# Row tiles of a two-layer graph kernel: TensorE transposes replaced by DMA transposes of f16 parts

**Profiler page.** The page is one execution under the profiler, slowest core; times in us unless marked ns, Lnnn a source line. Parts: engine busy times, 40 slices in busy tenths (PEclk is TensorE's granted clock), DMA queues, the critical chain, the costliest instruction groups (busy, mean ns, idle before and its releaser), DMA issues.

```text
span 361.2 us, 7984 instructions
## 1 busy us (share of the span) xinstructions
PE 341.7 (95%) x2780; PEld 272.8 (76%) x2780; DVE 250.6 (69%) x608; ACT 189.1 (52%) x306; POOL 60.2 (17%) x94
## 2 busy tenths in 40 slices
PE   0969998999999999999999999999999999999994
PEld 0858887998999999975876777677767776776683
DVE  3798898888887789555567557755765576558543
ACT  1647898888888884344442334343334433343350
POOL 1582333222222221120000000000000000000001
PEclk9999999999999999999999999999999999999998
DMA  7943354333333333003321331234123402340000
GB/s 232 383 186 117 125 178 166 118 118 116 116 116 116 116 116 118 0 0 118 117 70 65 131 131 47 84 131 131 32 99 131 131 15 116 131 131 15 13 6 29
DMA packets 10577, 38.89 MB, mean 108 GB/s; under 512 B 1216, under 2 KB 6208, under 8 KB 6720
## 3 DMA queue, kind: packets, MB, share of 16 engines
q1 hardware_dynamic: 10560, 38.67, 30.7%
HBM read 36.57 MB, written 2.10 MB: 107 GB/s over the span
## 4 chain that ended last, share of the span: by engine, by line
issue 56%; PE 32%; DVE 5%; ACT 2%; DMA 2%; POOL 1%; SPq 1%; POOLq 0%; DVEq 0%; ACTq 0%
PE ps_o L373 19%; PE ps_s L366 7%; PE ps_t L400 2%; PE ps_t L407 2%; DVE inc L797 2%; DMA bk_s<-in_bk 2%; DVE inc L707 2%; ACT mask L561 1%; PE ps_t L343 1%; PE ps_t L385 1%; POOL rstd L288 1%; DVE t_lo L717 1%; ACT t_hi L567 1%; DVE mask L786 1%; ACT sign L555 1%
## 5 line engine op out<-in xcount | busy, mean ns | idle before, releaser
L373 PE MATMUL ps_o<-v_split,t_hi 128*128 128x256 f16 x512 | 84.7, 273 | 0.0
L373 PE MATMUL ps_o<-x_split,t_hi 128*128 128x256 f16 x480 | 81.7, 273 | 0.2
L567 ACT CAST t_hi<-ps_t 128x512 f16<-128x512 f32 x60 | 35.1, 586 | 87.7 <-PE ps_t L366 87.7
L373 PE MATMUL ps_o<-v_split,t_lo 128*128 128x256 f16 x256 | 69.8, 273 | 0.0
L373 PE MATMUL ps_o<-x_split,t_lo 128*128 128x256 f16 x240 | 65.4, 273 | 0.0
L717 DVE TENSOR_TENSOR t_lo<-ps_s,t_hi 128x512 f16<-128x512 f32 x68 | 45.9, 685 | 19.6 <-ACT t_hi L567 19.5
L288 POOL TENSOR_TENSOR rstd<-var_eps,minus_half 128x1 f32<-128x1 f32 x32 | 20.7, 647 | 222.4 <-DVE var_eps L732 222.4
L373 PEld LDWEIGHTS ps_o<-v_split,t_hi 128*128 128x128 f16 x512 | 50.1, 98 | 5.6
L373 PEld LDWEIGHTS ps_o<-x_split,t_hi 128*128 128x128 f16 x480 | 46.3, 98 | 6.1 <-DVE t_lo L717 0.8
L483 PE MATMUL ps_s<-xt_hi,yt_hi 128*128 128x512 f16 x128 | 48.5, 379 | 0.0
L483 PE MATMUL ps_s<-xt_lo,yt_hi 128*128 128x512 f16 x128 | 48.5, 379 | 0.0
(11 more groups left out here) (90 smaller groups left out, 455.9 us busy)
## 6 DMA issues: line engine op xcount, KB each, us to landing
adj_s<-in_adj SPq DMA_DIRECT2D x30, 1024.0 KB, 5.1
adj_s<-in_adj SPq DMA_DIRECT2D x4, 512.0 KB, 6.7
xs<-in_x SPq DMA_DIRECT2D x4, 512.0 KB, 8.1
out<-out_t SPq DMA_DIRECT2D x16, 128.0 KB, 4.9
wq_s<-in_wq SPq DMA_DIRECT2D x1, 256.0 KB, 5.5
wk_s<-in_wk SPq DMA_DIRECT2D x1, 256.0 KB, 5.5
wv_s<-in_wv_t SPq DMA_DIRECT2D x1, 256.0 KB, 9.5
bv_s<-in_bv SPq DMA_DIRECT2D x1, 128.0 KB, 9.6
```

The lines of the kernel that those rows point to most:

```text
L373: last = nc.tensor.matmul(ps_o[b][:, 0:D], left[:, j, :], right[:, j, c:c + D], start=(j == 0 and a == 0), stop=(j == NT - 1 and a == 2))
L567: nc.scalar.copy(t_hi[b][:, g * LANES:(g + 1) * LANES, :], bank[:, :]).then_inc(hi_done, 1)
```

**Timings so far.**

- time, median of 3 (lowest to highest): 363.14 us (362.79 to 363.56)
- span of the profiled execution: 361.2 us
- PE (TensorE) busy: 341.7 us, 95%
- DVE (VectorE) busy: 250.6 us, 69%
- ACT (ScalarE) busy: 189.1 us, 52%
- POOL (GpSimd) busy: 60.2 us, 17%
- granted TensorE clock: full from the first slice to the last but one
- DMA: 38.89 MB, mean 108 GB/s

**Reference program.**

```python
def layer0(x, adj):
    head = (adj > 0).astype(f32)
    head = head / max(sqrt(sum(head * head, axis=-1)), 1e-12)
    inc = adj + head
    return (inc @ x) / sum(inc, axis=-1)

def layer1(x, adj, Wq, bq, Wk, bk, Wv, bv):
    q, k, v = x @ Wq.T + bq, x @ Wk.T + bk, x @ Wv.T + bv
    a = q @ k.T / sqrt(256) + adj + adj
    return softmax(a, axis=-1) @ v

x = layernorm(x + layer0(x, adj))
x = layernorm(x + layer1(x, adj, Wq, bq, Wk, bk, Wv, bv))
```

**Change tried.** The row tile is split into its f16 parts while it still lies in rows: ScalarE writes `row_hi` (128x2048) with one instruction and VectorE `row_lo` with one. SyncE then issues two DMA transposes per row tile, from `row_hi` to `t_hi` and from `row_lo` to `t_lo`, on the same queue as loads and stores. The TensorE transposes of `inc` and `prob` and their passage through PSUM are gone, 16 blocks for each of 32 tiles; the small transposes of the new `x` remain. `inc` has one buffer in place of two, and `prob` has two in place of one. In layer 2 the product of a tile comes two steps after its scores, not one. The value products (6 matmuls of 258 columns per tile) leave layer 1's steps and stand between the score chunks of tiles 1 and 2 of layer 2. The small split of `x` moves from GpSimd to VectorE, and the prologues and the orders of all engines are rewritten.

```diff
-        prob = adj_s[:, RING - 1, :]
         sign = sb("sign", [P, N], BF16)
-        mask = sb("mask", [P, N], BF16)
-        inc = [sb(f"inc{i}", [P, N]) for i in range(2)]
+        mask = [sb(f"mask{i}", [P, N], BF16) for i in range(2)]
+        inc = sb("inc", [P, N])
+        prob = [adj_s[:, RING - 1, :], inc[:, :]]
+        row_hi = [sb(f"row_hi{i}", [P, N], F16) for i in range(2)]
+        row_lo = [sb(f"row_lo{i}", [P, N], F16) for i in range(2)]
...
+            def turn_hi(m):
+
+                b = m % 2
+                if m >= 2:
+                    sp.wait_ge(prod_done, m - 1)
+                sp.wait_ge(row_hi_done, m + 1)
+                sp.dma_start_transpose(t_hi[b][:, :, :], row_hi[b][:, :]).then_inc(turned_hi[b], 16)
+
+            def turn_lo(m):
+
+                b = m % 2
+                sp.wait_ge(row_lo_done, m + 1)
+                sp.dma_start_transpose(t_lo[b][:, :, :], row_lo[b][:, :]).then_inc(turned_lo[b], 16)
...
+            for n in range(NT):
+                if n + RING < NT:
+                    load_adj1(n + RING)
+                elif n + RING < NT + 2:
+                    load_adj2(n + RING - NT)
+                turn_hi(n)
+                turn_lo(n)
+            for t in range(NT + 3):
+                if 1 <= t <= NT:
+                    turn_hi(NT + t - 1)
+                    turn_lo(NT + t - 1)
+                if t >= 3:
+                    store_out(t - 3)
+                if t + 2 < NT:
+                    load_adj2(t + 2)
...
+            def layer1_step(s, b, y=True):
+
+                pe.wait_ge(turned_hi[1 - b], turned_count(s - 1, 1 - b))
+                pe.wait_ge(turned_lo[1 - b], turned_count(s - 1, 1 - b))
+                if not isinstance(s, int) or s >= 3:
+                    pe.wait_ge(z_done, s - 2)
                 for g in range(NG):
-
-                    pe.wait_ge(lo_done, t * NG + (g + 1 - NG))
-                    if prod:
-                        if g == 0:
-                            pe.wait_ge(z_done, t - 2)
-                        product_group(1 - b, g, x_split)
-                        if g == 0 and late_xt:
-                            x1_transpose(t - 3, 1 - b, first=(late_xt == "first"))
-                        if g == vy:
-                            v_y_product(t - 3, first=(late_xt == "first"))
-                    if trans:
-                        for i in trans[g]:
-                            if i == 0:
-                                pe.wait_ge(inc_done, t + 1)
-                            transpose_group(inc[b], i, ps_s[i])
-                    elif g == NG - 2:
-                        x1_transpose(t - 2, b)
-                if trans and early_xt:
-                    x1_transpose(t - 2, b)
+                    product_group(1 - b, g, x_split)
+                    if g == 1:
+                        if y:
+                            y_product(s - 3)
+                        x1_transpose(s - 2, b)
...
-            def prob_transposes(t, c, reuse=True):
-
-                if c == 0:
-                    pe.wait_ge(exp_done, t + 1)
-                if reuse:
-                    pe.wait_ge(lo_done, (t + NT) * NG + (c - 1))
-                transpose_group(prob, c, ps_t[c % 2])
-
-            def prob_product(t, b, g):
-                if g == 0:
-                    pe.wait_ge(z_done, t + (NT - 1))
-                pe.wait_ge(lo_done, (t + NT) * NG + g + 1)
-                product_group(b, g, v_split)
+            def prob_product(t, b):
+                pe.wait_ge(z_done, t + (NT - 1))
+                pe.wait_ge(turned_hi[b], turned_count(t + NT, b))
+                pe.wait_ge(turned_lo[b], turned_count(t + NT, b))
+                for g in range(NG):
+                    product_group(b, g, v_split)
 
             def layer2_step(t, b):
 
 
                 for c in range(NG):
                     qk_chunk(t, b, c)
-                    prob_transposes(t - 1, c)
-                for g in range(NG):
-                    prob_product(t - 1, 1 - b, g)
-
-
-            v_y_product(NT - 2)
-            pe.wait_ge(lo_done, NT * NG)
-            qk_chunk(0, 0, 0, first=True)
+                prob_product(t - 2, b)
...
+            for t in range(1, 3):
+                for c in range(NG):
+                    qk_chunk(t, t % 2, c)
+                    for j in v_tiles(t, c):
+                        v_product(j)
...
-            def hi_group(n, b, g, bank):
-
-                act.wait_ge(trans_done, n + 1)
-                nc.scalar.copy(t_hi[b][:, g * LANES:(g + 1) * LANES, :], bank[:, :]).then_inc(hi_done, 1)
+            def row_hi_tile(m, b, src):
+
+                if not isinstance(m, int) or m >= 2:
+                    act.wait_ge(turned_hi[b], turned_count(m - 2, b))
+                nc.scalar.copy(row_hi[b][:, :], src).then_inc(row_hi_done, 1)
...
+            def v_tile(j):
+
+                bank = v_banks[j % LANES]
+                act.wait_ge(v_done, j + 1)
+                nc.scalar.activation(v_split[:, j, 0:D], bank[:, 0:D], ACT.Copy,
+                                     scale=1.0 / (X_SCALE * W_SCALE))
+                nc.scalar.activation(c_row[:, j:j + 1], bank[:, D:D + 1], ACT.Identity,
+                                     scale=2 * QK_SCALE / (X_SCALE * W_SCALE),
+                                     bias=c_bias[:, :]).then_inc(v_hi_done, 1)
...
+            def layer1_step(s, b, ahead=True, y=True, xt=True):
+
+                act.wait_ge(inc_done, s + 1)
+                row_hi_tile(s, b, inc[:, :])
+                if ahead:
+                    sign_tile(s + 2, b)
+                    mask_tile(s + 2, b)
+                if y:
+                    y_tile(s - 3)
+                if xt:
+                    xt_hi_tile(s - 2)
...
+            def exp_tile(t, b):
+
+                if not isinstance(t, int) or t >= 1:
+                    act.wait_ge(den_r_done, t)
+                if not isinstance(t, int) or t >= 2:
+                    act.wait_ge(row_lo_done, t + (NT - 1))
+                act.wait_ge(bias_done, t + 1)
+                nc.scalar.activation(prob[b], score, ACT.Exp, scale=2.0, bias=exp_bias[:, :],
+                                     accum_out=den[:, :]).then_inc(exp_done, 1)
+
+            def prob_hi_tile(t, b):
+                act.wait_ge(exp_done, t + 1)
+                row_hi_tile(t + NT, b, prob[b])
...
             def inc_tile(n, b):
 
                 dve.wait_ge(head_done, n + 1)
-                if not isinstance(n, int) or n >= 2:
-                    dve.wait_ge(trans_done, (n - 1) * NG)
+                dve.wait_ge(row_lo_done, n)
                 dve.wait_ge(deg_r_done, n)
                 nc.vector.scalar_tensor_tensor(
-                    out=inc[b][:, :], in0=mask[:, :], scalar=head_r[:, b:b + 1],
+                    out=inc[:, :], in0=mask[b][:, :], scalar=head_r[:, b:b + 1],
                     in1=adj_s[:, bass.ds(n % RING, 1), :],
                     op0=ALU.mult, op1=ALU.add, accum_out=deg[:, :]).then_inc(inc_done, 1)
                 dve.wait_ge(inc_done, n + 1)
                 nc.vector.reciprocal(deg_r[:, bass.ds(n, 1)], deg[:, :]).then_inc(deg_r_done, 1)
 
-            def lo_group(n, b, g, bank):
-
-                dve.wait_ge(hi_done, n + 1)
-                nc.vector.tensor_tensor(t_lo[b][:, g * LANES:(g + 1) * LANES, :],
-                                        bank[:, :].rearrange("p (a n) -> p a n", a=LANES),
-                                        t_hi[b][:, g * LANES:(g + 1) * LANES, :],
-                                        ALU.subtract).then_inc(lo_done, 1)
+            def row_lo_tile(m, b, src):
+
+                dve.wait_ge(row_hi_done, m + 1)
+                if not isinstance(m, int) or m >= 2:
+                    dve.wait_ge(turned_lo[b], turned_count(m - 2, b))
+                nc.vector.tensor_tensor(row_lo[b][:, :], src, row_hi[b][:, :],
+                                        ALU.subtract).then_inc(row_lo_done, 1)
...
+            def layer1_step(s, b, xt=True):
+
+                inc_tile(s, b)
+                edge(s - 2, b)
+                if xt:
+                    xt_lo_tile(s - 3)
+                x1_tile(s - 2, b)
+                row_lo_tile(s, b, inc[:, :])
...
-            def layer2_step(t, b, z=True, pv=True, y=True, reuse=True):
+            def layer2_step(t, b, z=True, y=True, v=False):
 
                 if z:
-                    attend(t - 2, b)
+                    attend(t - 3, 1 - b)
                 if y:
                     y_lo_tile(t + 1, 1 - b)
+                row_sum(t - 1)
                 for c in range(NG):
                     score_chunk(t, b, c)
-                    if c == 0 and pv:
-                        row_sum(t - 1)
-                    if pv:
-                        lo_group((t + (NT - 1)) * NG + c, 1 - b, c, ps_t[c % 2])
-                    if z and c == 1:
-                        out_tile(t - 2, b, reuse)
+                    if v:
```

(120 more changed lines are left out.)

327 lines of the change are left out of this document (97 added, 230 removed).

**Estimate beforehand.** The prediction took TensorE to bound both layers: 363 us, less 28 for transposes, plus 11 for value products and 4 for a tail, less 1 for an earlier first product, gives 349 us, 8 times in 10 between 322 and 400 us.

**Outcome.** The kernel now needs 1.4% more time.

The changed kernel takes 367.67 us (median of 4, 367.07 to 369.72), beside 363.35 us for the kernel before on the same chip. The recorded ratio is 1.0135, 95% interval 1.0102 to 1.0168: slower by 1.35% (the two medians alone are 1.2% apart). The profiled execution has a span of 364.6 us (361.2 us before).

A forecast was written before the change was run, and what follows sets the result against it.

The forecast's parts named there:

- the tail: End of layer 2: last tile passes two whole-row splits and a DMA transpose one after the other, some 4 us more.
- the value products: 96 matmuls at 0.11 us that layer 2 now pays on TensorE, 10.6 us more.
- the start: Start of the kernel: an earlier first product takes 1 us off.
- Layer 1's step: Layer 1 gains little: a round of VectorE's low part, DMA, products and next residual keeps the period at 8.5 us.
- The estimate for the landing: Layer 1: a DMA transpose queued behind a load lands in 4 to 4.5 us.
- TensorE's saving in layer 2: Layer 2: 16 transposes per tile leave TensorE, 1.7 us a tile, 28 us less; nothing else comes near its remaining 10.2 us.
- The strongest way to the other side: A DMA transpose takes 7 us or more: layer 1's period exceeds 11 us, layer 2's step fills, kernel near 400 us or above.

**Why the prediction was wrong.**

**The main cause.** The transposes that TensorE lost were a gain in layer 2 only. In layer 1 the way through the DMA engines took their place as the limit, and the value products were moved from there into layer 2, where TensorE is the limit. With layer 1 and its value products put back as before and the changed layer 2 kept, the kernel took 351.97 us, ratio 0.967 (0.962 to 0.972) to the kernel before; the whole change took 367.67 us. The layer 1 half of the change costs 15.7 us, the layer 2 half gains 11. The outcome is their difference. By the prediction's own terms the layer 2 half should have gained 24 us (28 less 4 for the tail) and the layer 1 half should have cost 10 (10.6 for the value products, less 1 at the start). Both halves missed to the same side.

**The steps that failed**, by the stretches of the changed kernel: the start, taken as 1 us sooner, was 7.1 us later; layer 1, taken as unchanged, took 4.3 us more; and layer 2 with its beginning and end, taken as 13 us less, took 8.2 us less. These are the 17.4 us between the forecast of -14 us and the +3.4 us on the span.

Inside the layer 1 half, single parts were tried on their own in the changed kernel: the value products put back saved 6.3 us (361.37 us), letting TensorE start on the high part before the low part has landed saved 7.3 us (360.34 us), and plain copies in place of the transposes saved 15.0 us (352.7 us, tiles untransposed, in both layers). These overlap and are not to be added.

**The start: wrong, the largest single miss.** The prediction took 1 us off for an earlier first product. The first residual (the sum `z` that closes a tile) came 7.1 us later, 35.4 instead of 28.2 us. TensorE stood 8.1 us for the first transpose, whose source had been ready at 13.3 us and which was issued at 20.2 us and took SyncE 5.95 us. Behind this idle stretch its first 16 products started 0.21 us apart and not 0.11. Before, TensorE had transposed the first tile by 15 us and begun its products there. Loads queued ahead are what delays the first transpose, not the transposing: with plain copies the first residual came as late (35.65 us), and with layer 1's loads from tile 4 on cut to 64 of 2048 columns, the first of which stands just ahead of the first transpose, TensorE's first product started 3.1 us sooner. What a better order could recover stays open: with the first transposes issued ahead of a load they mostly waited longer in the queue and the first residual came 1.7 us sooner, with nothing left in the kernel's time. TensorE's products also need the low part of `x`, which VectorE now makes and has ready at 23.5 us.

**Layer 1's step: the average right, in part by luck, and the beginning and end wrong.** The prediction gave 8.5 us, as before, from a round of the low part, DMA, products and residual. Measured were 8.59 us over the nine intervals after 76 us. But this is a mean of two steps, 7.95 and 9.4 us in turn, and the long one has a member that the prediction didn't know, the granted clock. Ahead of every second step TensorE idled 2.4 to 3.2 us, after which matmuls started 0.21 us apart for about 3 us. With filler matmuls in the idle stretches the clock stayed full and the step was 8.16 us with the same transposes, so a period of 8.5 us did not follow from the round alone; after idle stretches of 1.3 to 2.1 us, with plain copies, the clock stayed full too. The kernel's time with the fillers was the same (367.61 us). That the round counts was shown: without the wait for the low part ahead of the high part's products, 10 of 15 intervals fell to 8.1 us or less. The estimate for the landing, 4 to 4.5 us, held for the low part (4.3 us); the high part, issued behind a load, took 5.3 us. And VectorE, put at 7.3 us a tile, needs about 8 us: with plain copies the step was 8.0 us, and VectorE's idle stretches in it, short waits inside its own list, came to less than 0.9 us.

Against the kernel before, interval by interval, the 4.3 us (133.8 and 129.5 us) are 3.9 us in the fourth interval (12.3 and 8.4 us) and 2.1 us in the last three, less 1.6 us in the first, which was 14.1 us before and 12.5 us after; the steady steps in between gave and took nothing. In the fourth interval loads and transposes meet: with plain copies it took 8.1 us, and with the loads cut to 64 columns 9.4 us.

**TensorE's saving in layer 2: right in size, and the limit behind it was overlooked.** The prediction took 16 times 1.7 us, 28 us, and said that nothing else comes near TensorE's remaining 10.2 us. Its 11.8 us a tile was an average over unlike intervals; the steady step was 12.15 us before and 10.42 us after, so the 1.7 us held. But a round over ScalarE and VectorE takes 10.9 us: exponential, high part, `y` parts, first score chunk, low part, three more chunks, bias. The prediction took each engine's busy time and never added this chain up. In the changed kernel two exponentials in a row start 10.94 us apart (279.87 and 290.81 us) while TensorE's products of one tile and the next stay 10.42 us apart from 211 us on: TensorE's lead over this round hides it nearly to the end. Where the value products stay in layer 1 the lead is smaller and TensorE waits for the round in each step; in the changed kernel with them put back, layer 2 took 5.8 us of the 11 back. With VectorE's low part behind the scores as well, all 13 steps were 10.4 us.

**The beginning and the end of layer 2: underestimated.** The prediction had 4 us for a longer tail. From the last residual of layer 1 to the last of layer 2 TensorE had been idle for 0.8 us, and was now idle for 9.1 us: 5.1 us for the transposed low parts of the last two tiles (2.98 and 2.11 us), and the rest ahead of the first product, most of it (2.9 us) because VectorE had yet to split value rows. That is 8.3 us where 4 were forecast, and most of the 5 us that this stretch missed.

**The value products: right.** The prediction charged layer 2 with 10.6 us for all 16. With 14 of them put back, the stretch from layer 1 to the first residual of layer 2 was 9.5 us shorter. That they were a loss without any return follows from layer 1: its TensorE was busy 82% of the time from 76 to 150 us and had room for them, and layer 1 took no longer with them.

**The strongest way to the other side** was said to be a transpose of 7 us or more. It did not happen: at 4.3 us the kernel was already slower. And in the run with the low part behind the scores the high part took 7.7 us to land in the median and layer 2's step stayed at 10.4 us, so a late landing of that size doesn't fill that step. The time fell inside the stated range, 322 to 400 us, only because the range reached that far for the case of a much slower transpose; the forecast had too little margin for a new resource on the path, and named only its extreme failure.

**What to carry to other kernels.**

Work taken off the busiest engine is a gain only in the stages where that engine is the limit; look which stage is left with idle time, and leave the movable work there, not in the stage that is still full. Before trusting a saving, add up the round through every engine that a tile passes, queue and landing time included, and not each engine's busy time alone: here a round of 10.9 us over ScalarE and VectorE stood in layer 2 where the busiest engine needed 10.4, and an average of 8.6 us in layer 1 where busy times said 7.3. And in this kernel a DMA in place of an engine's instruction was late at the start, behind loads queued ahead of it.

**What the runs showed of the hardware.**

A DMA transpose of 128x2048 f16 landed 4.2 us after its issue at the least and in 4.3 us in the median of the low parts, a plain copy of the same 512 KB in 2.9 us in the median. From 76 to 150 us the DMA share was 0.96 with transposes and 0.60 with copies, over some 8.6 and 8.0 us a step; the load alone is 2.7 us a step (0.31 of 8.6 us with layer 1 as before). From these an estimate: a transpose takes about 2.8 us of all 16 engines and a copy about 1 us. It is rough, since shares of up to 1.06 occur. The Trainium skill ("Advanced Engine Details and Errata", section "X-Bar Transpose (TRN2)") says that transpose DMAs are as fast as regular ones, at 350 to 400 GB/s. The runs differ: 0.52 MB in 2.8 us is about 190 GB/s, and the measurement decides.

Issuing a transpose held SyncE for 1.3 us at the least, for 5 to 6 us behind a load of 1 MB early in layer 1, and for 10.0 us behind the loads at the start; issuing a plain copy of the same bytes at that place held it for 0.5 us.

GpSimd's instructions took longer in the changed kernel: `xs<-x_t,bv_s` took 2386 ns on average after and 858 ns before. No engine is shown to have waited for it, and its cause was not tried.
